# Softplus moved to TensorE and ScalarE in a fused attention and selective-scan kernel, its chain turned by half a round, its scratch loads split

## What was changed

- The two elementwise steps of softplus on VectorE (`prep_min`, `prep_sum`) and the three on GpSimd (`prep_w`, `prep_delta`, `prep_du`) are gone. Softplus is now formed in PSUM (`s_ps`) by three and then four TensorE multiplications with the identity, its negative and a constant; ScalarE makes the terms (`prep_z`, `prep_over`, `prep_far`, `prep_near`, `prep_ln`) and copies delta to `st`, VectorE multiplies delta by u.
- The chain starts in one round (`prep_z`, `prep_over`, `prep_far`, `prep_small` for the third round ahead) and ends in the next one.
- The input for k = 2 is made half by VectorE and half by GpSimd; B for k = 2 comes with the load of B and C (6 rows instead of 5).
- The sums over states go by k (four channel groups at once) and not by pair.
- Delta*u, delta, and B/C have semaphores and issues of their own.
- The loops over the chunks are unrolled (`turns` runs 7 bodies for each direction).

```diff
             def turns(eng, body):
                 with eng.Fori(0, UNITS) as u:
                     for i in range(K):
-                        body(Turn(u, i, 0))
-                        with eng.Fori(0, 2) as c2:
-                            for a in (1, 2):
-                                body(Turn(u, i, a, c2))
-                        for a in (5, 6):
+                        for a in range(NC):
                             body(Turn(u, i, a))
...
-                def spread(T, off):
-
-                    p, w = T.par(off), w_load[T.par(off)]
-                    sp.wait_ge(w_store, 32 * T.t(off) + 32)
+                def keep_bc(T, off):
+
+                    p = T.par(off)
+                    sp.wait_ge(bc_f, done(1, T.t(off)))
+                    if off == 2:
+                        sp.wait_ge(ld_bc[p], 64 * T.half(0) + 64)
+                    sp.dma_start(bc_dram[p], bcs[:, p, :]).then_inc(bc_store, 16)
+
+                def keep_delta(T, off):
+
+                    p = T.par(off)
+                    sp.wait_ge(dt_d, done(1, T.t(off)))
+                    sp.wait_ge(dt_u, done(1, T.t(off)))
+                    if off == 2:
+                        sp.wait_ge(ld_dl[p], 64 * T.half(0) + 64)
+                        sp.wait_ge(ld_du[p], 64 * T.half(0) + 64)
+                    sp.dma_start(dl_dram[p].rearrange("(a r) l -> r a l", r=P), st[:]).then_inc(dl_store, 16)
+
+                def spread_du(T, off):
+
+                    p = T.par(off)
+                    sp.wait_ge(dl_store, 16 * T.t(off) + 16)
+                    if off == 2:
+                        sp.wait_ge(dv_s, done(NK - 1, T.t(), NK - 2))
+                        sp.wait_ge(dp_s, done(3, T.t(), 2))
+                    rows = dl_dram[p, P:2 * P].rearrange("(e r) l -> r e l", r=DG)
+                    for j in range(NJ):
+                        sp.dma_start(wb[j * DG:(j + 1) * DG, p, DU:DU + NG, :], rows).then_inc(ld_du[p], 16)
+
+                def spread_delta(T, off):
+
+                    p = T.par(off)
+                    if off == 2:
+                        sp.wait_ge(e_s, done(PAIRS, T.t(), PAIRS - 1))
+                    rows = dl_dram[p, 0:P].rearrange("(e r) l -> r e l", r=DG)
+                    for j in range(NJ):
+                        sp.dma_start(wb[j * DG:(j + 1) * DG, p, DL:DL + NG, :], rows).then_inc(ld_dl[p], 16)
+
+                def spread_bc(T, off):
+
+                    p = T.par(off)
+                    sp.wait_ge(bc_store, 16 * T.t(off) + 16)
                     if off == 1:
                         sp.wait_ge(p_s, done(PAIRS, T.t(-1), PAIRS - 1))
-                        sp.wait_ge(e_s, done(PAIRS, T.t(-1), PAIRS - 1))
-                        sp.wait_ge(dv_s, done(NK - 1, T.t(-1), NK - 2))
-                        sp.wait_ge(dp_s, done(2, T.t(-1), 1))
-                    rows = dl_dram[p].rearrange("(e r) l -> r e l", r=DG)
+                        sp.wait_ge(dp_s, done(3, T.t(-1), 2))
                     for j in range(NJ):
-                        at = wb[j * DG:(j + 1) * DG, p]
-                        sp.dma_start(at[:, DL:BL, :], rows).then_inc(w, 16)
-                    for j in range(NJ):
-                        at = wb[j * DG:(j + 1) * DG, p]
-                        src = bc_dram[p:p + 1].rearrange("o (k j) l -> o j k l", j=NJ)[:, j, NK - 1:, :]
-                        sp.dma_start(at[:, BL:CN + NK, :], src.to_broadcast([DG, NK + 1, CH])).then_inc(w, 16)
-
-                def keep(T, off):
-
-                    p = T.par(off)
-                    sp.wait_ge(dt_u, done(1, T.t(off)))
-                    if off == 2:
-                        sp.wait_ge(w_load[p], 128 * T.half(0) + 128)
-                    sp.dma_start(dl_dram[p].rearrange("(a r) l -> r a l", r=P), st[:]).then_inc(w_store, 16)
-                    sp.wait_ge(bc_f, done(1, T.t(off)))
-                    sp.dma_start(bc_dram[p], bcs[:, p, :]).then_inc(w_store, 16)
+                        src = bc_dram[p:p + 1].rearrange("o (k j) l -> o j k l", j=NJ)[:, j, NK - 2:, :]
+                        sp.dma_start(wb[j * DG:(j + 1) * DG, p, BL:CN + NK, :],
+                                     src.to_broadcast([DG, NK + 2, CH])).then_inc(ld_bc[p], 16)
 
                 def body(T):
                     v = T.u * NC + T.c
                     if T.i == 3:
                         load_skip(v, T.u, T.c, T.par())
-                    spread(T, 1)
-                    if T.i == 3 and T.a == 5:
+                    spread_bc(T, 1)
+                    keep_bc(T, 2)
+                    if T.i == 3 and T.c == 5:
                         sp.wait_ge(cv_mm, done(1, (T.u + 1) * NC + (NC - 1)))
                         load_conv((T.u + 2) % UNITS)
+                    keep_delta(T, 2)
+                    spread_du(T, 2)
+                    spread_delta(T, 2)
                     if T.i == 3:
                         store_tail(v, T.u, T.c, T.par())
-                    keep(T, 2)
...
-                def sum_states(T, off, s):
-
-                    pe.wait_ge(p_s, done(PAIRS, T.t(off), s))
-                    if s < 2:
+                def sum_states(T, off, k):
+
+                    pe.wait_ge(p_s, done(PAIRS, T.t(off), 2 * k + 1))
+                    if k == 0:
                         pe.wait_ge(yev, done(1, T.t(off - 1)))
-                    for i in (0, 1):
-                        g = 2 * (s % 2) + i
-                        mm = pe.matmul(y_ps[g * DG:(g + 1) * DG, 0:CH], sum_n[:], prod[:, s % 4, i, :],
-                                       start=(s < 2), stop=(s >= PAIRS - 2), tile_position=(0, g * DG))
+                    for g in range(NG):
+                        mm = pe.matmul(y_ps[g * DG:(g + 1) * DG, 0:CH], sum_n[:],
+                                       prod[:, (2 * k + g // 2) % 4, g % 2, :],
+                                       start=(k == 0), stop=(k == NK - 1), tile_position=(0, g * DG))
                     mm.then_inc(y_mm, 1)
+
+                def prep_small(T, off):
+                    t = T.t(off)
+                    pe.wait_ge(dt_r, done(1, t))
+                    pe.wait_ge(dt_d, done(1, t - 1))
+                    pe.wait_ge(dt_u, done(1, t - 1))
+                    pe.matmul(S, ident[:], da[:], start=True, stop=False)
+                    pe.matmul(S, ident[:], de[:], start=False, stop=False)
+                    pe.matmul(S, neg_ident[:], dq[:], start=False, stop=True).then_inc(dt_w, 1)
+
+                def prep_delta(T, off):
+                    pe.wait_ge(dt_ln, done(1, T.t(off)))
+                    pe.matmul(S, neg_log[:], ones[:, 0:1].to_broadcast([P, CH]), start=True, stop=False)
+                    pe.matmul(S, ident[:], dq[:], start=False, stop=False)
+                    pe.matmul(S, ident[:], dr[:], start=False, stop=False)
+                    pe.matmul(S, ident[:], da[:], start=False, stop=True).then_inc(dt_mm, 1)
 
...
                     pe.matmul(M, w_dt[:, T.q(off), :], inputs(T, off), start=True, stop=True).then_inc(z_mm, 1)
 
                 def prep_bc(T, off):
-                    pe.wait_ge(z_x, done(1, T.t(off)))
+                    if off < 2:
...
                 def body(T):
                     v, v1 = T.u * NC + T.c, (T.u + 1) * NC + T.c
                     spread_b(T, 0, 1)
+                    sum_states(T, -1, 2)
+                    sum_states(T, -1, 3)
+                    spread_b(T, 0, 2)
                     m_read(T)
+                    prep_bc(T, 2)
+                    prep_delta(T, 2)
+                    pe.wait_ge(bc_f, done(1, T.t(2)))
                     x_made(T)
-                    prep_z(T, 2)
-                    sum_states(T, -1, 6)
-                    sum_states(T, -1, 7)
-                    spread_b(T, 0, 2)
+                    prep_z(T, 3)
                     sum_states(T, 0, 0)
-                    prep_bc(T, 2)
                     spread_b(T, 1, 0)
-                    sum_states(T, 0, 1)
-                    sum_states(T, 0, 2)
-                    if T.i == 2:
-                        conv(v1, T.c, (0, 1, 2), T)
-                    sum_states(T, 0, 3)
                     if T.i == 0:
                         pe.wait_ge(yev, done(1, T.t(-1)))
                         tail_mean(v, T.c, T)
                     if T.i == 1:
                         tail_var(v, T)
                     if T.i == 2:
-                        conv(v1, T.c, (3, 4, 5), T)
+                        conv(v1, T.c, range(6), T)
                     if T.i == 3:
                         tail_out(v, T)
-                    sum_states(T, 0, 4)
-                    sum_states(T, 0, 5)
+                    sum_states(T, 0, 1)
...
                 def prep_z(T, off):
                     t, q = T.t(off), T.q(off)
                     act.wait_ge(z_mm, done(1, t))
-                    act.wait_ge(dt_p, done(1, t - 1))
+                    act.wait_ge(dt_mm, done(1, t - 1))
```

(208 more changed lines are left out.)

25 lines of the change are left out of this document (15 added, 10 removed).

## The program it belongs to

```python
dbl = jnp.einsum('bkdl,kcd->bkcl', xs, x_proj_W)
dts, Bmat, Cmat = jnp.split(dbl, [R, R + N], axis=2)
delta = jax.nn.softplus(jnp.einsum('bkrl,kdr->bkdl', dts, dt_W) + dt_b[None, :, :, None])
...
def step(h, inp):
    d, u, Bv, Cv = inp
    dA = jnp.exp(d[..., None] * A)
    h = h * dA + (d * u)[..., None] * Bv[:, :, None, :]
    return (h, jnp.einsum('bkdn,bkn->bkd', h, Cv))
```

## Where the time went without the edit

| what | value |
|---|---|
| median of 3 runs | 27437.92 us (27422.52 to 27461.09) |
| profiled execution, its time / its span | 27423.58 us / 27421.7 us |
| busy over the span | VectorE 23276.7 us (85%), TensorE 21834.4 (80%), GpSimd 20974.6 (76%), ScalarE 14845.8 (54%) |
| VectorE, 10000 to 20000 us: idle before the inputs L1196, by DMA / by TensorE | 77.4 us / 48.2 us |
| VectorE, same stretch: centring from PSUM, L1230, 128x448 | 621 ns each |
| ScalarE, same stretch: decays L959 | 3957.4 us busy, 628 ns each |
| ScalarE, same stretch: one preparation, L978 to L995 | 543 to 622 ns each |
| granted TensorE clock in two rounds, 11993.1 to 12042.7 us | 0.57 |
| loads of delta and delta*u / of B and C: one round, issue to landing | 4 x 448.0 KB, 7.5 us / 4 x 280.0 KB, 11.8 us |

### One profiled run, no edit

The page is one execution under the profiler, slowest core; times in us unless marked ns, Lnnn a source line. Parts: engine busy times, 40 slices in busy tenths (PEclk is TensorE's granted clock), DMA queues, the critical chain, the costliest instruction groups (busy, mean ns, idle before and its releaser), DMA issues. The chain is left out here.

```text
span 27421.7 us, 290943 instructions
## 1 busy us (share of the span) xinstructions
PE 21834.4 (80%) x55856; PEld 5999.8 (22%) x55856; DVE 23276.7 (85%) x15613; ACT 14845.8 (54%) x28754; POOL 20974.6 (76%) x12348
## 2 busy tenths in 40 slices
PE   9999999877777777777777777777777777777778
PEld 3444444311111111111111111111111111111113
DVE  4444444499999999999999999999999999999995
ACT  2222222366666666666666666666666666666665
POOL 0000000299999999999999999999999999999995
PEclk9999999877777777777767777777777777777778
DMA  0000000176766767667677676766767667676675
GB/s 17 21 18 14 14 14 15 47 152 150 151 150 150 151 150 151 151 150 151 150 151 150 150 152 149 151 151 150 151 149 151 151 150 151 150 151 150 151 151 134
DMA packets 1992044, 3400.92 MB, mean 124 GB/s; under 512 B 156984, under 2 KB 1981816, under 8 KB 1981952
## 3 DMA queue, kind: packets, MB, share of 16 engines
q1 hardware_dynamic: 1990656, 3386.61, 56.5%
HBM read 2842.64 MB, written 543.20 MB: 123 GB/s over the span
## 5 line engine op out<-in xcount | busy, mean ns | idle before, releaser
L1188 DVE TENSOR_TENSOR_SCAN hb<-ex,hb 128x898 f32<-128x898 f32 x7168 | 14304.8, 2017 | 2.9 <-issue 1.8
L1096 POOL TENSOR_TENSOR prod<-hb,wb 128x896 f32<-128x896 f32 x7168 | 13725.6, 1926 | 713.2 <-DVE hb L1188 477.0
L959 ACT ACTIVATE ex<-wb,A 128x448 f32<-128x448 f32 x14340 | 8557.9, 628 | 7318.0 <-DVE hb L1188 6767.0
L803 PE MATMUL y_ps<-prod,sum_n 128*32 128x448 f32 x28704 | 7894.7, 759 | 4321.8 <-POOL prod L1096 3700.3
L1196 DVE TENSOR_TENSOR hb<-wb,d_ps 128x1792 f32<-128x1792 f32 x2689 | 5388.3, 2004 | 356.9 <-DMA wb<-scratch_bc 178.6
L793 PE MATMUL d_ps<-bcs,sel_b 32*128 32x448 f32 x5378 | 3954.9, 826 | 958.9 <-DVE hb L1196 853.5
L547 POOL TENSOR_TENSOR xh<-xc,rs 128x448 f32<-128x448 f32 x112 | 142.5, 1294 | 5111.0 <-ACT rs L500 5111.0
L1106 POOL TENSOR_TENSOR hb<-wb 128x896 f32<-128x896 f32 x1792 | 3738.2, 2086 | 0.0
L803 PEld LDWEIGHTS y_ps<-prod,sum_n 128*32 128x32 f32 x28704 | 1058.7, 125 | 10088.9 <-POOL prod L1096 7268.7
L516 ACT ACTIVATE pex<-pp 112x448 f32<-112x448 f32 x1568 | 851.6, 543 | 3609.2 <-PE pp L384 3575.0
L584 DVE TENSOR_TENSOR acc<-acc,pex 112x448 f32<-112x448 f32 x1512 | 959.6, 635 | 2047.2 <-ACT pex L516 2037.2
(11 more groups left out here) (146 smaller groups left out, 17875.8 us busy)
## 6 DMA issues: line engine op xcount, KB each, us to landing
wb<-scratch_dl SPq DMA_DIRECT2D x3588, 448.0 KB, 7.5
wb<-scratch_bc SPq DMA_DIRECT2D x3588, 280.0 KB, 11.8
scratch_dl<-st SPq DMA_DIRECT2D x898, 448.0 KB, 2.7
scratch_bc<-bcs SPq DMA_DIRECT2D x898, 56.0 KB, 2.5
xc_pad<-scratch_xn SPq DMA_DIRECT2D x34, 841.0 KB, 17.5
xc_pad<-scratch_xn SPq DMA_DIRECT2D x34, 840.8 KB, 19.9
xg<-in_x SPq DMA_DIRECT2D x9, 3136.0 KB, 10.2
scratch_xn<-xnp SPq DMA_DIRECT2D x8, 3364.0 KB, 9.5
```

Source lines behind the costliest of these rows:

```text
L803: mm = pe.matmul(y_ps[g * DG:(g + 1) * DG, 0:CH], sum_n[:], prod[:, s % 4, i, :], start=(s < 2), stop=(s >= PAIRS - 2), tile_position=(0, ...
L959: ins = act.activation(ex[:, s % 2, 512 * i + 63 * (1 - i):512 * i + 63 * (1 - i) + CH], wb[:, T.par(off), DL + g, :], ACT.Exp, scale=A[:, ...
L1096: pool.tensor_tensor(prod[:, s % 4, :, :], state(k)[:, g:g + 2, :], wb[:, T.par(), CN + k:CN + k + 1, :].to_broadcast([P, 2, CH]), ALU.mult)\
L1188: dve.tensor_tensor_scan(o, a, o, 0.0, ALU.mult, ALU.add).then_inc(h_s, 1)
```

## Timing with the edit

Run time went down by 4.8%.

The changed kernel takes 26111.77 us (median of 4 runs, 26092.68 to 26116.57) against 27431.63 us for the kernel before on the same chip: a ratio of 0.9519, 95% interval 0.9507 to 0.9531, 1320 us less. The profiled execution has a span of 26114.5 us.

A forecast was written before the change was run, and what follows sets the result against it. VectorE bounds the 896 scan rounds, GpSimd just behind; VectorE's 1.6 us less a round, minus 0.2 us for waits, gives 1.4 us times 896, 1250 us less: 26190 us, range 25700 to 26900 us.

The forecast's parts named there:

- VectorE's sum: Scan round on VectorE: loses minimum 0.60, maximum-and-sum 0.66, half an input about 1.0 us; gains delta*u 0.62; net 1.6 us less.
- GpSimd's sum: Scan round on GpSimd: loses three preparations of 1.13 us each, gains a half input of 2.09 us; 1.3 us less.
- The step on the loads: Loads issued apart: take away nearly all of VectorE's waits for DMA, 0.2 us a round.
- the allowance for waits: Two new ScalarE steps just ahead of decays that the scans wait for: 0.2 us a round allowed.
- TensorE was forecast at 21.6 us a round: TensorE: seven multiplications add 7.2 us, state sums save about 3.8 us; at clock 0.71 close under the new round.
- feared slow case: TensorE, at clock near 0.57 and in order with sums, sets rounds of 25 us or more: 28250 us; slower: chance 0.10.

## Afterwards

### Why the forecast time held, and which of its steps did not

The main cause: VectorE and GpSimd together set the scan round, before and after, and the change takes work from both. VectorE's busy time for a round fell from 23.39 to 21.89 us and GpSimd's from 23.07 to 21.82, at 96 to 97% busy in both kernels; the round fell from 24.13 to 22.68 us, 1300 of the 1320 us measured. VectorE lost two steps of softplus (0.60 and 0.66 us a round) and half of one scan input (0.94) and took on delta*u (0.60); GpSimd lost three steps of 1.13 us and took on that half for 2.09. That neither engine can take the other's work for nothing is shown by runs. With half of one scan input moved to GpSimd in the kernel before and nothing else, the time rose by 1501 us (GpSimd 97% busy, VectorE 87%). With that half back on VectorE in the changed kernel it was 26666.59 us, 555 more (VectorE 98%, GpSimd 86%). With delta*u moved to GpSimd it was 26518.83 us, 407 more (GpSimd 99%, VectorE 93%).

Point by point:

- The time: forecast 26190 us with a round of 22.7 us, measured 26111.77 and 22.68. The forecast's 1.4 us less a round is VectorE's 1.6 less 0.2 allowed for new waits; the 0.2 us that it promised from the loads do not enter it, and GpSimd's 1.3 us alone would have left 22.8 us and not the 22.6 named.
- VectorE's sum, 1.6 us less a round: 1.50 measured as busy time. Its parts come to 1.6, but consecutive instructions overlap a little, and that overlap fell from 0.96 to 0.80 us a round (the groups' times summed, less the busy time). The halved input takes 1.06 us instead of 2.00 (its group's mean fell from 2004 to 1686 ns), delta*u 0.60 instead of the 0.62 taken from a like operation.
- GpSimd's sum, 1.3 us less: 1.25 measured, and its idle time fell from 1.05 to 0.86 us a round, which the sum did not have.
- The step on the loads: the prediction had the apart loads take away VectorE's waits for DMA, 0.2 us a round. The waits did go, but not by the loads' earlier issue: with them issued together and late again the kernel took 26101.6 us and had no such waits either. That kernel kept a semaphore for each load, and there the transfers of B and C landed after VectorE's first input had started in 409 of 441 rounds. In the kernel before that input waited for them too, by the shared semaphore, without reading them. So the trace points to the semaphores as what removed the waits; no run took them back alone. Where the shared semaphore stayed and GpSimd was loaded more, in the kernel before with the moved half, the waits grew to 386.0 us in 10000.
- The step that failed is the allowance for waits, 0.2 us a round for new steps ahead of the decays. The scans wait 0.43 us, nearly all of it for ScalarE, where they waited for nothing before. The inputs wait 0.27 us for `d_ps`, 0.12 before, and the sum had no term for that. It came out even because VectorE's old idle time, 0.73 us a round, went as well: 0.19 us for DMA, 0.34 for TensorE's tails, 0.12 for its spreads. The prediction named only the waits for DMA among these. 0.79 took the place of 0.73, and that the two came so close was luck.
- TensorE was forecast at 21.6 us a round at a clock of 0.71. The seven multiplications cost 7.8 us (7.2 forecast) and the sums fell from 8.8 to 4.2 us (5.0 forecast), but the clock did not stay: it rose to 0.85, and TensorE is busy 18.7 us. With three further multiplications it rose to 0.88; with two left out it fell to 0.82, and the kernel took 26001.44 us, only 110 less. A clock that rises with added work fits what the Trainium skill says in TensorE: Matmul & The Clock Gate, What's actually happening, that the throttled state is the default and activity releases it. The feared slow case, TensorE's added work at a clock of 0.57, did not come: no kernel here with the added work had a mean clock below 0.82 in this stretch.
- The slow case also feared TensorE's order, in which the new steps stand among the sums that free GpSimd's buffers. That was sound as a mechanism: three multiplications more just ahead of the spread of B cost 1207 us with TensorE idle 17% of the time. VectorE's waits for the spread grew from 120.5 to 904.4 us in 10000, and GpSimd's for the sums from 61.4 to 871.0.

The turn by half a round, the sums by k and the unrolled loops were not undone by themselves. Of the turn the trace shows only where the steps stand: the chain's first half runs on TensorE after the last sum it does in the round, the second half early in the next.

### What to carry to other kernels

Where two engines are both over 95% busy and feed one another, as here, count what a change takes from each of them: work moved from one to the other cost 407, 555 and 1501 us in three moves here, and paid only up to the balance. Take work off both first, to engines with room, and then move the share that evens them out. The room of the engine that receives it is not its idle share but the slack at the place in its order where the work goes (three multiplications on a TensorE idle 17% of the time cost 1207 us). And let an instruction wait only for the transfers that it reads: look at what landed last ahead of it, and whether it uses that.

### What the runs showed of the hardware

TensorE's busy time is not a fixed price list. Its clock has two levels here: a multiplication of 448 columns in f32 takes 1.86 us as a pair of records at 1.2 GHz (granted clock 0.50) and 0.92 us at 2.4 GHz (granted clock 1.00). The first line is of the kernel before, the second of the changed one:

```profile
12018.09 1.86 PE L808 MATMUL m_ps<-xT,w_dt 128*128 x2
12015.49 0.92 PE L854 MATMUL m_ps<-xT,w_dt 128*128 128x448 f32 x2
```

Among these kernels, the more multiplications there were in a round, the more of the time had the higher level: the mean granted clock was 0.71 in the kernel before and 0.70 with only the half input moved, 0.82 with five of the new multiplications a round, 0.84 to 0.85 with seven and 0.88 with ten. Leaving out two multiplications, 2.8 us of work, saved 1.1 us.

The Trainium skill warns in Perfetto Trace Analysis, Optimizing Scalar/DVE Operations, that VectorE and GpSimd share an SBUF read port, so that moving work between these two might not help. Here moving half an input gained 555 us once GpSimd had room, and GpSimd's product took 1926 ns before and 1929 after. By the Trainium skill's SBUF — State Buffer, Who interferes with whom, a VectorE instruction with at most one SBUF input outside the two-port modes does not contend; the scans, inputs and delta*u here each read one of two operands from PSUM, and the trace agrees as far as these durations go.
